# Probabilities stationary in the weighting of a graph attention kernel on eight cores

## The chip, the cores and the metric

The kernel runs on the 8 cores of one Trainium2 chip, each with its own part of the work and nothing exchanged between them. The metric is device microseconds of the slowest core. In a core, TensorE multiplies matrices (it loads one operand, the stationary one, and streams the other through, column by column; results go to PSUM, 8 banks of 512 fp32 columns), VectorE (DVE), ScalarE (ACT) and GpSimd (POOL) work elementwise, and SyncE issues the DMAs. Each engine takes its instructions in the order in which they are written and waits on semaphores.

## The reference

Two layers over 4096 nodes with 128 features and one dense 4096 x 4096 matrix `adj`. The second one is what the change touches: attention with the weights of a softmax, applied to the normalised features.

```python
h = relu(layernorm(x))
agg = adj @ h                                   # layer 0: message, then a GRU cell
x = x + gru_cell(relu(agg @ W_msg.T + b_msg), h, W_ih, W_hh, b_ih, b_hh)
h = relu(layernorm(x))                          # layer 1
norm2 = norm(h, axis=1)
cos = beta * (h @ h.T) / (norm2 @ norm2.T + EPS)
P = softmax(cos + (1.0 - adj) * NEG, axis=1)
x = x + P @ h
```

## The kernel before, in words

Each core owns 512 nodes, but computes layer 0 for all 4096 in eight groups (stages) of 512, its own group first. The matrix comes in 1 MB loads through a ring of four (`adj_ring`), two *pieces* a load, 128 pieces in all, 16 a group. A piece of the first group and the last two of every later one are multiplied in fp32 as they are (*whole*, L805); the others are split by ACT (L375) and VectorE (L571) into fp16 high and low parts, and TensorE takes three fp16 products for each half (L819 to L821). A slot of the ring is free again when the split, or for a whole piece the product, is done, and SyncE then issues the next load.

The order on every engine comes from one table of steps: slot s is piece s, and every step of a group has its slot behind the group's last piece. So a group's GRU (L825, L403 to L411, L607 to L622), the turn of its result (L792), the residual (L630), the norms (ACT L427), VectorE's chain for their inverse (L646 to L650, small instructions, each linked to the one before) and ACT's scaled values `h` (L442) run among the pieces of the next group. Then TensorE turns these values (L792, `ps<-ident,h`), ACT and VectorE take them as fp16 keys (L450, L677), and four *tiles* of 128 keys can be attended to. The last group has no pieces behind it: this stretch is called the tail.

For each tile t of 32: the product of keys and queries is three fp16 passes (L887 to L889) into one of two PSUM banks, `LOG[t % 2]`; `add_mask` on VectorE (L691) adds the mask into one of three buffers `p32`; `probs` on ACT (L454) takes the exponential; `weigh` on TensorE (L916) adds values^T x probabilities into the bank `OUT`, with the values stationary and 512 probability columns moving. The product of t waits for `add_mask` of t-2.

The softmax's denominators are the sums of the probabilities over all keys. GpSimd adds up the probabilities of the first 28 tiles into `p_sum` (L350); `add_mask` waits for it too before it overwrites a buffer. `p_sum` and the last four tiles are then multiplied by a column of ones on TensorE (`add_to_denominators`, L894, probabilities stationary, one column moving). At the end ACT takes `OUT` in two halves (L488), TensorE turns four blocks (L792, `ident,aggT`), and VectorE inverts the denominators (L743), scales and adds the residual (L746), and the result is stored (L323).

An fp32 product stands in the trace as two weight loads and two passes; a turn as one of each. If a rare case of small norms is flagged, the attention is done again by a general path; it is not taken here.

## Time and profile before

| what | before |
|---|---|
| median of three runs | 371.93 us (371.66 to 372.59) |
| the profiled execution, span of the slowest core | 366.2 us, 5.7 us less than that median |
| spans of the eight cores | 354.4 to 366.2 us |
| TensorE (PE) busy | 312.7 us, 85% |
| VectorE (DVE) busy | 279.6 us, 76% |
| ScalarE (ACT) busy | 207.7 us, 57% |
| GpSimd (POOL) busy | 40.6 us, 11%, of it 28 additions to `p_sum` 39.4 us |
| the weighting products (L916) | 64 passes, 38.8 us |

The span is from the first to the last instruction of a core. PE's matmuls are pipelined: a row's duration includes the way through the array, so the pace is read from the starts of neighbouring rows. PEld rows are weight loads. A row "x8" merges eight instructions: its duration is from the first one's start to the last one's end. "idle before <-releaser" says how long the engine had been idle and what ended it. The granted clock is given as a share of 2.4 GHz.

### The profile page before, as it was taken

Reading aid. Unit: us, or ns where it says so; the run is one execution under the profiler, and the core shown is the slowest. Engines: PE = TensorE matmul, PEld = TensorE weight load, DVE = VectorE, ACT = ScalarE, POOL = GpSimd, SP = SyncE. Lnnn points to the kernel's source line nnn. Section 1 sums busy time; section 2 is a strip of 40 time slices with the busy share of each in tenths; the row PEclk is TensorE's granted clock in tenths of the full one; section 3 lists DMA queues with packets and bytes.
Section 4 is the critical chain, followed back from the end, with each engine's and each line's share of the span. In section 5 each row is a group of like instructions: output and inputs, shape, how many; then the busy total and the mean of one; then the engine's idle time right before and its main releaser. Section 6 shows DMA issues by size and latency. Waiting matters only on the chain.

```text
span 366.2 us, 4908 instructions; the slowest of 8 cores (354.4 to 366.2 us)
## 1 busy us (share of the span) xinstructions
PE 312.7 (85%) x1133; PEld 144.8 (40%) x1133; DVE 279.6 (76%) x552; ACT 207.7 (57%) x365; POOL 40.6 (11%) x36
## 2 busy tenths in 40 slices
PE   0199929987999799989998999899989998943994
PEld 0044404443444344444444444444444444311462
DVE  3889997987788798969887989798879887176301
ACT  0639054746784588558845885588458843442300
POOL 1000000000031103110311031103110211022000
PEclk9999987999999999999999999999999999995655
DMA  5979869983799579947994799479947960000000
GB/s 129 332 278 289 283 225 286 323 316 116 236 292 339 169 211 321 328 173 243 304 337 150 238 298 340 161 235 321 336 142 267 295 242 0 1 1 0 2 0 33
DMA packets 11407, 78.68 MB, mean 215 GB/s; under 512 B 1520, under 2 KB 1520, under 8 KB 2032
## 3 DMA queue, kind: packets, MB, share of 16 engines
q1 hardware_dynamic: 11088, 78.32, 66.2%
q8 instruction: 12, 0.20, 0.2%
q14 instruction: 19, 0.16, 0.2%
q10 hardware_dynamic: 288, 0.00, 0.0%
HBM read 78.06 MB, written 0.26 MB: 214 GB/s over the span
## 4 chain that ended last, share of the span: by engine, by line
PE 33%; DVE 27%; DMA 15%; issue 11%; ACT 10%; DVEq 2%; ACTq 0%; SPq 0%
DMA adj_ring<-adj_t 15%; PE ps L825 7%; PE ps L916 4%; PE ps L819 4%; DVE hT L584 4%; DVE split_lo L571 4%; PE ps L821 4%; PE ps L820 4%; PE ps L805 4%; DVE ln_t L521 3%; ACT h L442 3%; PE ps L792 2%; ACT z L417 2%; ACT sq L427 2%; DVE ln_y L522 2%
## 5 line engine op out<-in xcount | busy, mean ns | idle before, releaser
L571 DVE SCALAR_TENSOR_TENSOR split_lo<-adj_ring,split_hi 128x1024 f16<-128x1024 f32 x98 | 121.5, 1267 | 18.4 <-ACT split_hi L375 13.7
L375 ACT ACTIVATE split_hi<-adj_ring 128x1024 f16<-128x1024 f32 x98 | 100.3, 1049 | 32.2 <-DMA adj_ring<-adj_t 29.9
L819 PE MATMUL ps<-split_hi,h_hi 128*128 128x512 f16 x196 | 75.5, 385 | 7.1 <-DVE split_lo L571 7.1
L820 PE MATMUL ps<-split_lo,h_hi 128*128 128x512 f16 x196 | 75.4, 385 | 0.0
L821 PE MATMUL ps<-split_hi,h_lo 128*128 128x512 f16 x196 | 75.1, 383 | 0.0
L805 PE MATMUL ps<-adj_ring,h 128*128 128x512 f32 x120 | 57.8, 625 | 17.2 <-ACT h L364 17.2
L350 POOL TENSOR_TENSOR p_sum<-p_sum,p 128x512 f32<-128x512 f32 x28 | 39.4, 1407 | 291.7 <-ACT p L454 291.5
L916 PE MATMUL ps<-p,h 128*128 128x512 f32 x64 | 38.8, 692 | 4.4 <-ACT p L454 4.3
L805 PEld LDWEIGHTS ps<-adj_ring,h 128*128 128x128 f32 x120 | 22.6, 199 | 40.2 <-issue 40.1
L454 ACT ACTIVATE p<-p,p_bias,logit_scale_of_keys 128x512 f32<-128x512 f32 x32 | 25.6, 805 | 17.1 <-DVE p L691 17.0
L819 PEld LDWEIGHTS ps<-split_hi,h_hi 128*128 128x128 f16 x196 | 19.4, 99 | 37.0 <-issue 20.2
L691 DVE SCALAR_TENSOR_TENSOR p<-mask_ring,mask_scale_of_keys,ps 128x512 f32<-128x512 f32 x32 | 23.6, 743 | 10.1 <-PE ps L889 7.9
L820 PEld LDWEIGHTS ps<-split_lo,h_hi 128*128 128x128 f16 x196 | 19.4, 99 | 29.4 <-issue 12.1
L821 PEld LDWEIGHTS ps<-split_hi,h_lo 128*128 128x128 f16 x196 | 19.4, 99 | 23.9 <-issue 1.4
L825 PE MATMUL ps<-msgT,wT 128*128 128x512 f32 x48 | 24.7, 595 | 0.4 <-ACT zT L407 0.3
L442 ACT ACTIVATE h<-z,h_scale 128x128 f32<-128x128 f32 x32 | 10.2, 390 | 24.3 <-DVE h_scale L650 24.3
L825 PE MATMUL ps<-hT,wT 128*128 128x512 f32 x48 | 23.2, 592 | 0.0
L792 PE MATMUL ps<-ident,h 128*128 128x128 f32 x64 | 10.3, 285 | 14.5 <-ACT h L442 14.5
L683 DVE TENSOR_TENSOR mask_ring<-mask_ring,own_max_broadcast 128x2048 f32<-128x2048 f32 x8 | 18.3, 2291 | 1.4 <-DVE mask_scale_of_keys L658 1.4
L584 DVE TENSOR_TENSOR hT<-hT,adj_ring 128x1024 f32<-128x1024 f32 x14 | 17.1, 1223 | 1.1
L364 ACT ACTIVATE h<-xs,ln_shift,ln_scale 128x128 f32<-128x128 f32 x32 | 12.6, 480 | 9.4 <-DVE ln_shift L543 9.4
L916 PEld LDWEIGHTS ps<-p,h 128*128 128x128 f32 x64 | 13.0, 216 | 11.3 <-issue 8.6
(98 smaller groups left out, 301.0 us busy)
## 6 DMA issues: line engine op xcount, KB each, us to landing
adj_ring<-adj_t SPq DMA_DIRECT2D x64, 1024.0 KB, 8.8
mask_ring<-adj_t SPq DMA_DIRECT2D x8, 1024.0 KB, 11.8
xs<-x_nodes SPq DMA_DIRECT2D x1, 1280.0 KB, 11.6
xs<-x_nodes SPq DMA_DIRECT2D x1, 512.0 KB, 7.4
wT<-weights_t SPq DMA_DIRECT2D x1, 448.0 KB, 18.4
xs<-x_nodes SPq DMA_DIRECT2D x1, 256.0 KB, 2.9
out_nodes<-x_rest SPq DMA_DIRECT2D x1, 256.0 KB, 3.0
bias<-biases ACTq DMA_DIRECT2D x1, 3.5 KB, 3.1
```

What stands on the lines that cost most here:

```text
L350: nc.gpsimd.tensor_tensor(p_sum[:, :], p_sum[:, :], p32[:, t % PB, :], ALU.add).then_inc(s_sum, 1)
L375: nc.scalar.activation(split_hi[:, splits(n) % SPLIT, :, :], piece(n), ACT.Copy, scale=A_SCALE).then_inc(s_hi, 1)
L454: nc.scalar.activation(p32[:, t % PB, :], p32[:, t % PB, :], ACT.Exp, bias=p_bias[:, :], scale=c_exp[:, t:t + 1]).then_inc(s_p, 1)
L571: nc.vector.scalar_tensor_tensor(out=split_lo[:, slot, :, :], in0=piece(n), scalar=A_SCALE, in1=split_hi[:, slot, :, :], op0=ALU.mult, op1 ...
L584: nc.vector.tensor_tensor(mx[:, :, :], before, piece(n), ALU.max).then_inc(s_mx, 1)
L691: nc.vector.scalar_tensor_tensor(out=p32[:, t % PB, :], in0=masks(t // Q)[:, t % Q, :], scalar=c_mask[:, t:t + 1], in1=LOG[t % 2], op0=ALU ...
L805: last = nc.tensor.matmul(AGG[c % 2], lhsT=h0[:, j, :], rhs=piece(n)[:, q, :], start=j == 0, stop=j == NT - 1)
L819: nc.tensor.matmul(AGG[c % 2], lhsT=h0_hi[:, j, :], rhs=hi, start=j == 0, stop=False)
L820: nc.tensor.matmul(AGG[c % 2], lhsT=h0_hi[:, j, :], rhs=lo, start=False, stop=False)
L821: last = nc.tensor.matmul(AGG[c % 2], lhsT=h0_lo[:, j, :], rhs=hi, start=False, stop=j == NT - 1)
L825: return nc.tensor.matmul(dst, lhsT=wT[:, w, :], rhs=rhs, start=start, stop=stop, skip_group_check=True)
L916: nc.tensor.matmul(OUT, lhsT=vals[:, t, :], rhs=p32[:, t % PB, :], start=t == 0, stop=t == NT - 1).then_inc(s_pv, 1)
```

## The change

The two operands of the weighting change places. The probabilities of a tile become stationary, in four blocks of 128 queries, and the tile's values move, with one more column behind them that holds `H_SCALE`, the same scale as the values. Each block's product so has 129 columns: 128 features and the denominator, with queries on the partitions, which is the layout of the output. The four results stand in halves of two banks. With that GpSimd's sum, the one-column products, ACT's copies and the four last turns are dropped, and the table of values has rows of 132 elements in place of 128. The output takes two banks, so the products of keys get one; the tail's odd tiles use the bank of the first aggregate instead.

```diff
-    h0 = sb("h0", [P, NT, D])
+    vals = sb("h0_then_values_and_ones", [P, NT, VALS])
+    h0 = vals[:, :, 0:D]
...
-    LOG = [ps[:, 5, :], ps[:, 6, :]]
-    OUT = ps[:, 7, :]
-    TURNED = [GA, GB]
+    LOG = ps[:, 5, :]
+    OUT = [ps[:, 6 + r // 2, HALF_BANK * (r % 2):HALF_BANK * (r % 2) + D + 1] for r in range(R)]
+    DENOMINATORS = ps[:, 6:8, :].rearrange("p b (r c) -> p (b r) c", c=HALF_BANK)[:, :, D]
...
+    def log_bank(t):
+
+        return AGG[0] if SLOT[t] >= NPIECE and t % 2 else LOG
+
+    def log_before(t):
+
+        return next((i for i in range(t - 1, -1, -1) if log_bank(i) is log_bank(t)), None)
...
-        nc.gpsimd.memset(ones[:, :], 1.0).then_inc(s_id, 1)
-        nc.gpsimd.memset(p_sum[:, :], 0.0).then_inc(pool_seq, 1)
-        pool.wait_ge(pool_seq, 1)
-
-        def add_up(t):
-            pool.wait_ge(s_p, t + 1)
-            if t:
-                pool.wait_ge(s_sum, t)
-            nc.gpsimd.tensor_tensor(p_sum[:, :], p_sum[:, :], p32[:, t % PB, :], ALU.add).then_inc(s_sum, 1)
-
-        for t in range(SUMMED):
-            add_up(t)
+        nc.gpsimd.memset(vals[:, :, D:D + 1], H_SCALE).then_inc(s_id, 1)
...
-        def take_weighted(used, weighted):
-            act.wait_ge(used, NT)
-            for half in (slice(0, HALF), slice(HALF, CH)):
-                nc.scalar.activation(weighted_t[:, half], OUT[:, half], ACT.Copy,
-                                     scale=1.0 / H_SCALE).then_inc(weighted, 1)
-
-        take_weighted(s_pv, s_wt)
...
                 dve.wait_ge(s_pv, t - PB + 1)
-                dve.wait_ge(s_sum, min(t - PB + 1, SUMMED))
             nc.vector.scalar_tensor_tensor(out=p32[:, t % PB, :], in0=masks(t // Q)[:, t % Q, :], scalar=c_mask[:, t:t + 1],
-                                           in1=LOG[t % 2], op0=ALU.mult, op1=ALU.add).then_inc(s_add, 1)
+                                           in1=log_bank(t), op0=ALU.mult, op1=ALU.add).then_inc(s_add, 1)
...
-        def output(turned, staged):
-
-            link(nc.vector.reciprocal(den_inv[:, :], GC[:, 0:R]))
-            for r in range(R):
-                dve.wait_ge(turned, r // 2 + 1)
-                last = nc.vector.scalar_tensor_tensor(out=o_sb[:, r, :], in0=TURNED[r // 2][:, r % 2 * P:(r % 2 + 1) * P],
+        def output(used, staged):
+
+            dve.wait_ge(used, NT)
+            link(nc.vector.reciprocal(den_inv[:, :], DENOMINATORS))
+            for r in range(R):
+                last = nc.vector.scalar_tensor_tensor(out=o_sb[:, r, :], in0=OUT[r][:, 0:D],
                                                       scalar=den_inv[:, r:r + 1], in1=x1_own[:, r, :],
                                                       op0=ALU.mult, op1=ALU.add)
...
         def logits(t):
             pe.wait_ge(s_kl, t // R + 1)
-            if t >= 2:
-                pe.wait_ge(s_add, t - 1)
+            before = log_before(t)
+            if t == 0:
+                pe.wait_ge(s_ql, 1)
+            elif before is None:
+                pe.wait_ge(s_aggT, NCH - 1)
             else:
-                pe.wait_ge(s_ql, 1)
+                pe.wait_ge(s_add, before + 1)
+            product_of_keys(log_bank(t), t).then_inc(s_log, 1)
...
+        def add_to_output(probs, t):
+
+            for r in range(R):
+                last = nc.tensor.matmul(OUT[r], lhsT=block_cols(probs, r), rhs=vals[:, t, 0:D + 1],
+                                        start=t == 0 and r % 2 == 0, stop=t == NT - 1, skip_group_check=True)
             return last
...
         def weigh(t):
             pe.wait_ge(s_p, t + 1)
-            if t == SUMMED:
-                pe.wait_ge(s_x1, NCH)
-                pe.wait_ge(s_sum, SUMMED)
-                add_to_denominators(p_sum, True, False)
-            if t >= SUMMED:
-                last = add_to_denominators(p32[:, t % PB, :], False, t == NT - 1)
-                if t == NT - 1:
-                    last.then_inc(s_dps, 1)
-            nc.tensor.matmul(OUT, lhsT=vals[:, t, :], rhs=p32[:, t % PB, :], start=t == 0, stop=t == NT - 1).then_inc(s_pv, 1)
+            add_to_output(p32[:, t % PB, :], t).then_inc(s_pv, 1)
```

TensorE in the tail, from the product of keys of tile 30 on, before (L887 to L889 are the product, L894 the one-column products, L916 the weighting):

```order
L888 MATMUL ps<-q_lo,k_hi 128x512
L889 MATMUL ps<-q_hi,k_lo 128x512
L894 MATMUL ps<-ones,p_sum 128x1 [waits probs_ready,x1_ready,probs_summed]
L894 MATMUL ps<-ones,p_sum 128x1 x3
L894 MATMUL ps<-ones,p 128x1 x4
L916 MATMUL ps<-p,h 128x512
L887 MATMUL ps<-q_hi,k_hi 128x512 [waits k_lo_ready,logits_ready]
L888 MATMUL ps<-q_lo,k_hi 128x512
L889 MATMUL ps<-q_hi,k_lo 128x512
L894 MATMUL ps<-ones,p 128x1 [waits probs_ready]
L894 MATMUL ps<-ones,p 128x1 x3
L916 MATMUL ps<-p,h 128x512
```

And the same place after (L869 to L871 are the product now, L876 the weighting):

```order
L870 MATMUL ps<-q_lo,k_hi 128x512
L871 MATMUL ps<-q_hi,k_lo 128x512
L876 MATMUL ps<-h_then_values_and_ones,p 128x129 [waits probs_ready]
L876 MATMUL ps<-h_then_values_and_ones,p 128x129 x3
L869 MATMUL ps<-q_hi,k_hi 128x512 [waits k_lo_ready,logits_ready]
L870 MATMUL ps<-q_lo,k_hi 128x512
L871 MATMUL ps<-q_hi,k_lo 128x512
L876 MATMUL ps<-h_then_values_and_ones,p 128x129 [waits probs_ready]
L876 MATMUL ps<-h_then_values_and_ones,p 128x129 x3
```

Nothing changed places: the one-column products are gone, and one product of 512 columns is four of 129.

VectorE at the end of the program before, from the last three `add_mask` (L691) to the output (L743, L746), and behind it the same place after (L669, L722, L724):

```order
L668 TENSOR_REDUCE worst_norm_inv<-ps 128x1 [waits worst_norm_inv_turned]
L669 TENSOR_SCALAR eps_counts_flag<-worst_norm_inv 128x1 [waits dve_seq]
L691 SCALAR_TENSOR_TENSOR p<-mask_ring,mask_scale_of_keys,ps 128x512 [waits products_ready,probs_used,probs_summed] x3
L743 RECIPROCAL denominators_inverted<-ps 128x4 [waits denominators_ready]
L746 SCALAR_TENSOR_TENSOR x_rest<-ps,denominators_inverted,x_own 128x128 [waits dve_seq,weighted_turned]
L746 SCALAR_TENSOR_TENSOR x_rest<-ps,denominators_inverted,x_own 128x128 [waits weighted_turned] x3
```

```order
L647 TENSOR_REDUCE worst_norm_inv<-ps 128x1 [waits worst_norm_inv_turned]
L648 TENSOR_SCALAR eps_counts_flag<-worst_norm_inv 128x1 [waits dve_seq]
L669 SCALAR_TENSOR_TENSOR p<-mask_ring,mask_scale_of_keys,ps 128x512 [waits products_ready,probs_used] x3
L722 RECIPROCAL denominators_inverted<-ps 128x4 [waits probs_used]
L724 SCALAR_TENSOR_TENSOR x_rest<-ps,denominators_inverted,x_own 128x128 [waits dve_seq]
L724 SCALAR_TENSOR_TENSOR x_rest<-ps,denominators_inverted,x_own 128x128 x3
```

The same instructions stand there; the wait for GpSimd's sum is gone, and the output waits for the last weighting itself instead of for the turns. GpSimd's own list ends after the memset of the column.

## Rows read from the trace of the kernel before

**Rows 1.** Cores: span in us, mean granted TensorE clock.
```profile
core 1: 366.2 us, clock 0.940
core 6: 363.6 us, clock 0.952
```

**Rows 2.** Waits, 100 to 325 us, core 1: total us, times, longest.
```profile
ACT split_hi L375 <- DMA adj_ring<-adj_t: 15.4, 10, 3.0
...
PE ps L792 <- ACT h L442: 8.5, 6, 1.9
```

**Rows 3.** Timeline of the sixth stage, core 1: start, us, instruction.
```profile
303.75 1.26 POOL L350 TENSOR_TENSOR p_sum<-p_sum,p 128x512 f32<-128x512 f32 x1 [4.91 <-ACT p L454]
303.85 1.19 DVE L521 TENSOR_TENSOR ln_t<-ln_t,ln_h 128x8 f32<-128x8 f32 x1
...
308.90 0.63 PE L792 MATMUL ps<-ident,h 128*128 128x128 f32 x4 [1.42 <-ACT h L442]
```

**Rows 4.** Line 521, 100 to 325 us: duration ns min/median/max, first and last start.
```profile
L521 DVE TENSOR_TENSOR ln_t<-ln_t,ln_h x18: 166/168/1202, 121.3 to 306.5; 128x8 f32<-128x8 f32 x18
```

**Rows 5.** Timeline of the last group's norms and keys, core 1.
```profile
330.51 2.84 POOL L350 TENSOR_TENSOR p_sum<-p_sum,p 128x512 f32<-128x512 f32 x2 [4.15 <-ACT p L454]
330.98 0.97 DVE L646 TENSOR_SCALAR ln_va<-n 128x4 f32<-128x4 f32 x1 [0.17 <-DVE mask_ring L683]
...
332.14 1.24 DVE L516 TENSOR_SCALAR ln_h<-ln_va 128x8 f32<-128x8 f32 x1
...
340.73 0.59 PE L887 MATMUL ps<-q_hi,k_hi 128*128 128x512 f16 x1
```

**Rows 6.** Windows of core 1: PE, PEld, DVE, ACT, POOL busy, clock, DMA.
```profile
344.43:346.54 2.11, 2.11 (x17) 2.11 (x17) 0.71 (x2) 1.52 (x2) 0.00 (x0) 0.84 0.03 8
346.54:366.30 19.76, 14.66 (x40) 8.78 (x40) 2.06 (x6) 1.47 (x3) 0.00 (x0) 0.50 0.05 16
```

**Rows 7.** Lines 894 and 916 of core 1: columns as in rows 4.
```profile
L894 PE MATMUL ps<-ones,p_sum x8: 242/250/250, 344.4 to 345.2; 128*128 128x1 f32 x8
...
L916 PE MATMUL ps<-p,h x64: 592/592/1201, 109.8 to 359.1; 128*128 128x512 f32 x64
```

**Rows 8.** Timeline, core 1: products, weighting and turns with their weight loads.
```profile
292.01 0.38 PE L888 MATMUL ps<-q_lo,k_hi 128*128 128x512 f16 x1
292.01 0.10 PEld L889 LDWEIGHTS ps<-q_hi,k_lo 128*128 128x128 f16 x1
...
292.44 1.02 PE L916 MATMUL ps<-p,h 128*128 128x512 f32 x2
...
301.51 0.57 PEld L792 LDWEIGHTS ps<-ident,h 128*128 128x128 f32 x4
...
301.72 0.60 PE L792 MATMUL ps<-ident,h 128*128 128x128 f32 x4
```

**Rows 9.** Timeline of the last four tiles and the output, core 1.
```profile
344.43 1.02 PE L894 MATMUL ps<-ones,p_sum 128*128 128x1 f32 x8 [0.31 <-ACT p L454]
...
346.54 2.06 PE L916 MATMUL ps<-p,h 128*128 128x512 f32 x2
...
349.67 1.71 PE L894 MATMUL ps<-ones,p 128*128 128x1 f32 x8
...
351.23 2.05 PE L916 MATMUL ps<-p,h 128*128 128x512 f32 x2
...
358.06 2.06 PE L916 MATMUL ps<-p,h 128*128 128x512 f32 x2
...
361.51 1.13 DVE L746 SCALAR_TENSOR_TENSOR x_rest<-ps,denominators_inverted,x_own 128x128 f32<-128x128 f32 x4 [3.02 <-PE ps L792]
```

**Rows 10.** Timeline, core 1: `add_mask` of tile 2, product of tile 3.
```profile
112.63 0.74 DVE L691 SCALAR_TENSOR_TENSOR p<-mask_ring,mask_scale_of_keys,ps 128x512 f32<-128x512 f32 x1
...
114.99 0.38 PE L887 MATMUL ps<-q_hi,k_hi 128*128 128x512 f16 x1
```

**Rows 11.** Timeline of the one-column products of core 6.
```profile
347.51 1.02 PE L894 MATMUL ps<-ones,p_sum 128*128 128x1 f32 x8 [0.31 <-ACT p L454]
...
349.29 1.87 PE L916 MATMUL ps<-p,h 128*128 128x512 f32 x2
```

More of the change, by code:

```diff
@@ L22 @@
 WHOLE = 2
+VALS, HALF_BANK = D + 4, 256
 GROUPS = ((0, 4), (4, 12), (12, 32))
@@ L147, in build_program @@
     p32 = sb("p32", [P, PB, CH])
-    p_sum = sb("p_sum", [P, CH])
     den_inv = sb("denominators_inverted", [P, R])
     q_nodes = sq
-    weighted_t, o_sb = aggT, x1_rest
+    o_sb = x1_rest
     norm_row, factor = mx_t, tT
@@ L441, in h1_values @@
             for r in range(R):
-                last = nc.scalar.activation(vals[:, R * g + r, :], z1[:, r, :], ACT.Copy, scale=h_scale[:, r:r + 1])
+                last = nc.scalar.activation(vals[:, R * g + r, 0:D], z1[:, r, :], ACT.Copy, scale=h_scale[:, r:r + 1])
             last.then_inc(s_h1, 1)
@@ L871, in keys @@
                 for r in range(R):
-                    last = turn(block_cols(LOG[1], r), q_nodes[:, r, :])
+                    last = turn(block_cols(LOG, r), q_nodes[:, r, :])
                 last.then_inc(s_qps, 1)
@@ L876, in keys @@
             for r in range(R):
-                last = turn(block_cols(GB, r), vals[:, R * g + r, :])
+                last = turn(block_cols(GB, r), vals[:, R * g + r, 0:D])
             last.then_inc(s_kps, 1)
@@ L938, in _ @@
                 for r in range(R):
-                    last = turn(block_cols(LOG[0], r), block_cols(mx_t, r))
+                    last = turn(block_cols(LOG, r), block_cols(mx_t, r))
                 last.then_inc(s_mps, 1)
@@ L943, in _ @@
                 for r in range(R):
-                    last = turn(block_cols(LOG[1], r), m_rep[:, r, :])
+                    last = turn(block_cols(LOG, r), m_rep[:, r, :])
                 last.then_inc(s_mbps, 1)
@@ L975, in _ @@
             for r in range(R):
-                last = turn(block_cols(LOG[1], r), m_rep[:, r, :])
+                last = turn(block_cols(AGG[0], r), m_rep[:, r, :])
             last.then_inc(s_gnps, 1)
```

57 lines of the change are left out of this document (14 added, 43 removed).

## The prediction, made before the changed kernel ran

> **What bounds the kernel now.** I read the spans of the cores first. Core 1 is the slowest at 366.2 us, core 6 is next at 363.6 [rows 1]; the median of the runs is 371.93, so 5.7 us lie outside the span. I make the sum on core 1 and look at core 6 at the end, since the slowest core sets the time.
>
> TensorE is busy for 85% of the span. Between 100 and 311 us, six stages of about 36 us each, it runs without a gap except once per stage: before the turn of the keys (L792) it waits for ACT's values (L442), 8.5 us in six waits on core 1 [rows 2]. What makes it wait is a chain of small VectorE instructions for the inverse norms (L646 to L650). The reader is to see one thing in it: the first L521 takes 1.19 us where its median is 0.17 [rows 4]. It starts 0.1 us after GpSimd's addition to `p_sum` and ends within 0.03 us of that addition's end, and TensorE's keys turn follows at 308.90 after 1.42 us of idling [rows 3]. The line has 18 instructions in the six stages, maximum 1202 [rows 4]. Five of the stages have one long L521, and the fourth has a long L522 in its place.
>
> After 322 us there are no pieces left to hide anything. The same chain stalls twice in the last group (L646 0.97 us, L516 1.24 us, ending with GpSimd's two additions), and the last four tiles' products cannot start before their keys are ready; the first of them, L887, starts at 340.73 [rows 5]. From there TensorE sets the end, with a granted clock of 0.50 from 346.54 on, the lower of its two levels, 1.2 GHz [rows 6].
>
> **Part 1: the weighting itself.** Before, a tile is two passes of 512 columns that start 0.43 us apart (1.02 us for two with one of 592 ns [rows 7, 8]), 0.86 us. After, it is four products in two passes each: eight weight loads of fp32 probabilities and eight passes of 129 columns. Two things bound the pace of such a pass. The load: the sums of the probabilities load the same fp32 blocks, and eight passes with one column take 1.02 us of which one takes 0.25 (the same pass has a median of 250 ns), so they start 0.11 us apart [rows 7, 9]. The columns: 129/512 of 0.43 is 0.108 us. If load and columns overlap, the pace is the larger, 0.112, and a tile takes 8 x 0.112 = 0.90 us, 0.04 more than before. If not, it is 0.112 + 0.108 = 0.22 and a tile takes 1.76 us, 0.90 more. Rows nearest to it: the fp16 load for L889 starts together with L888's product at 292.01 and the columns go on at full pace (two products in the 0.43 us to 292.44); four turns of 128 fp32 columns, whose four loads take 0.57 us beside them, take 0.60 us (three starts and one whole turn of 0.27), so they start 0.11 apart, the columns' own time [rows 8]. Loads are hidden there. What no row shows is a load as long as the columns that are to hide it. I take overlap, since the turns are the nearest, and keep the other end. At half the clock the columns take 2 x 0.108 = 0.216 us a pass, 1.73 us for a tile against 2 x 0.86 before: no change.
>
> The Trainium skill's page "TensorE: Matmul & The Clock Gate" (Part 3, The mechanism) says that a weight load overlaps with running matmuls only when it targets another row group; these loads use the whole array, so by it the pace would be the sum of both. The trace's fp16 loads and turns disagree with that reading [rows 8]. By it the time would be that of the second rival below.
>
> In the stages, 24 tiles x 0.04 = 1 us of extra work falls on a TensorE that has 8.5 us of waits; with Part 2 taking 6 of these, the remaining 2.5 hide it on core 1. Taken at 0 to +1, I use 0.2.
>
> **Part 2: GpSimd's additions go**, all 28, and with them the stalls. In each of six stages the chain to the keys gets 1.03 us shorter (1.19 - 0.17), and the wait it ends is 1.4 us on average. What is late next: the same loads and splits arrive as before, and the load that refills the ring in the next stage is released by the two whole pieces right behind the keys' turn, so it moves forward with it. The DMA wait that ACT has in the stages (15.4 us in ten waits [rows 2]) is measured from that release and does not grow. So 6 x 1.03 = 6.2 us, less the 0.2: 6.0. Bounds: where a wait is under 1.03, only that much goes; and 0 if the stage is really paced elsewhere (first rival). In the last group the chain has no cover at all: 0.97 - 0.17 and 1.24 - 0.17 make 1.9 us, all on the path.
>
> `add_mask` also loses its wait for `probs_summed`; it never ended last there, so 0. The same for the memsets at the start, 0.
>
> **Part 3: one bank for the products of keys.** Among the pieces, the product of tile t now waits for `add_mask` of t-1, not t-2. In the narrowest case, tile 3, `add_mask` of tile 2 ends at 113.37 and the product starts at 114.99 [rows 10]: 1.6 us to spare. If VectorE were 1.6 us later there, TensorE with all the pieces behind it would wait. Cost 0, with VectorE freed of stalls rather lengthened. In the tail the product alternates between bank 5 and the first sum's bank, two as before, so 0.
>
> **Part 4: the end.** Gone are five groups of eight one-column passes. On core 1: from 344.43 to 346.54, 2.11 us, for the first two groups, and 349.67 to 351.23, 1.56, for each of the three others [rows 9]. That is 2.11 + 3 x 1.56 = 6.8 us, and TensorE is busy without a gap there. What could be late next is the last tile's own chain (product, `add_mask`, exp: 0.75 + 0.81 and two hand-overs, about 1.8 us); the weighting of tiles 29 and 30 stands between (2 x 1.7 at the lower clock, 2 x 0.9 at the upper) and covers it, at the upper clock just. I take 6.8, bound 6.3.
>
> Behind the last product (358.06 + 2.06 = 360.12): now ACT's halves, four turns, then VectorE until 361.51 + 1.13 = 362.64 [rows 9], 2.5 us. After: hand-over 0.1, reciprocal 0.18 and a link 0.1, and the same four instructions, at 1.13 us: 1.5. It saves 1.0.
>
> **Sum on core 1:** 6.0 + 1.9 + 6.8 + 1.0 = 15.7, span 350.5. **Core 6:** its clock is at the upper level in more of the tail; the groups take 1.78 us for the first two (347.51 to 349.29), and 0.8 to 1.1 for each of the others at the pace of 0.11 [rows 7, 11], 4.5 in all. Stages 5.8 if they go as on core 1, chain 1.9, end 0.8: 13.0, span 350.6. The two meet, so the slowest core is at about 350.6, and with 5.7 outside I predict **356.5 us**.
>
> **The clock as a bound.** On core 1 the granted clock has a mean of 0.84 over the first two one-column groups, so it fell while they ran, and is 0.50 from there to the end [rows 6]. Without these groups it may stay up: TensorE's remaining work from 340.73 on is some 12 us at the lower and some 8 at the upper level, so a slowest core at the upper level ends 3 us sooner, 353; a core like 6 that falls to the lower one, 3 us later, 359.5.
>
> **Rivals.**
> First: the keys' wait is not what paces the stages, but the DMA ring is (ACT waits 15.4 us for loads [rows 2], more than TensorE waits in all). Then a shorter chain is given back as a later wait for loads, and only the tail's 1.9 + 6.8 + 1.0 = 9.7 remain: 362 us. For it: the rate of loads would have to rise by 3%. Against: loads are released by the very event that moves. Chance 0.17.
> Second, on the other side: fp32 loads of 0.11 us are not hidden under 129 columns. Every pass takes 0.22 instead of 0.112. In each stage TensorE has 4 x 0.90 = 3.6 us more to do, less its wait of 1.4: +2.2, 13 us in six. The last tiles add five times 0.9 at the upper or 1.7 at the lower clock, 4.5 to 8.5. Less 9.7: +8 to +12, some **381 us**. It decides from about 0.19 us a pass; below that the change still gains. For it: no row shows a load of this length under so few columns. Against: every load that the trace shows is hidden. Chance 0.12.
> Third: all terms come and the clock stays up on every core, and the stage gains more than the waits show: under 352 us. Chance 0.11.
> The forecast has 0.60.
>
> **How the numbers follow.** Range: 352 to 363.5 holds the forecast with its clock bounds (353 to 359.5) and the first rival (362), and leaves out the second and third. A measurement of this kernel can tell 0.3%, about 1.1 us, from no change. Faster: 0.60 + 0.17 + 0.11 = 0.88, less 0.01 for a pace in between that meets zero; slower: 0.12; same: 0.01.
>
> **What would show it.** The eight passes of a tile start 0.11 us apart at the upper clock (0.22 at the lower), not 0.22. L521 has a maximum near 170 ns. The keys' wait sums to 2 to 3 us in the stages instead of 8.5, and the first product of tile 28 starts near 332.8 on a core like core 1. From the end of the last weighting to VectorE's last instruction it is 1.5 us. It is wrong if tiles take over 1.2 us, if the stages stay at 36 us with the stalls gone (then look at ACT's wait for loads), or if TensorE waits for `add_mask` before the product of keys among the pieces.

## The result and the profile after

| what | before | after |
|---|---|---|
| median (range) of five runs each on one chip | 371.93 us (371.60 to 372.59) | 351.11 us (350.37 to 352.81) |
| ratio, with its 95% interval | | 0.9504 (0.9459 to 0.9550) |
| the profiled execution: time, slowest span | span 366.2 us | 352.81 us, span 351.2 us |
| PE / DVE / POOL busy | 312.7 / 279.6 / 40.6 us | 302.0 / 267.5 / 0.8 us |

Some executions of a kernel here run in a slower state, in which the cores of one die show a lower clock; ratios and intervals leave these out, medians and ranges do not.

The change is worth 4.5 to 5.4%. The median lies 5.4 us below the predicted 356.5 and 0.9 us below the low end of the range. On another chip the same kernel gave 350.34 us (349.50 to 350.59, six runs) beside 367.76 for the kernel before, a ratio of 0.9555 (0.9499 to 0.9611).

First the cores of the changed kernel, as in [rows 1]: span and mean granted TensorE clock.

```profile
core 0: 348.5 us, clock 0.966
...
core 6: 341.5 us, clock 0.972
core 7: 351.2 us, clock 0.966
```

Two things differ from [rows 1]. No core has a mean clock of 0.94 or 0.95 any more; and the time, 352.81 us, is only 1.6 us more than the slowest span.

Then the weighting itself, the two lines of L876 on core 7 (duration ns min/median/max, as in rows 4) and one tile of it in the timeline with what comes behind it, against [rows 7, 8]:

```profile
L876 PEld LDWEIGHTS ps<-h_then_values_and_ones,p x256: 186/192/338, 113.4 to 346.3; 128*128 128x128 f32 x128
L876 PE MATMUL ps<-h_then_values_and_ones,p x256: 273/275/554, 113.6 to 346.4; 128*128 128x129 f32 x128
```

```profile
292.98 1.08 PEld L876 LDWEIGHTS ps<-h_then_values_and_ones,p 128*128 128x128 f32 x8
293.19 1.05 PE L876 MATMUL ps<-h_then_values_and_ones,p 128*128 128x129 f32 x8
...
294.08 0.38 PE L795 MATMUL ps<-split_hi,h_hi 128*128 128x512 f16 x1
...
336.58 1.93 PE L876 MATMUL ps<-h_then_values_and_ones,p 128*128 128x129 f32 x8
...
338.40 0.59 PE L869 MATMUL ps<-q_hi,k_hi 128*128 128x512 f16 x1
```

From the first pass at 293.19 to the next product at 294.08 it is 0.89 us for eight passes, 0.111 us each: the row's 1.05 us holds the way of the last one through the array. At the lower clock it is (338.40 - 336.58) / 8 = 0.23 at most. Eight loads (1.08 us from the first start to the last end) and eight passes (1.05 us) lie beside each other with only the first load's 0.21 us ahead: the loads are hidden under the columns.

Next VectorE's chain for the norms. The line that had a maximum of 1202 ns in [rows 4] is L500 now (over the whole span here, 33 instructions):

```profile
L500 DVE TENSOR_TENSOR ln_t<-ln_t,ln_h x33: 162/167/179, 7.0 to 333.0; 128x8 f32<-128x8 f32 x27, 128x4 f32<-128x4 f32 x3, 128x20 f32<-128x20 f32 x3
```

And the waits from 90 to 310 us (total us, times, longest), first on core 1, the counterpart of [rows 2], then on core 7:

```profile
ACT split_hi L363 <- DMA adj_ring<-adj_t: 17.4, 7, 3.7
...
PE ps L768 <- ACT h_then_values_and_ones L430: 2.6, 5, 0.9
```

```profile
ACT split_hi L363 <- DMA adj_ring<-adj_t: 21.1, 13, 3.5
...
PE ps L768 <- ACT h_then_values_and_ones L430: 3.7, 6, 1.3
```

On core 1 TensorE's wait before the turn of the keys fell from 8.5 to 2.6 us, and ACT's wait for loads grew from 15.4 to 17.4 us. In the mean of the eight cores the first went from 7.4 to 2.7 us and the second from 10.8 to 16.6. Core 7 alone can't be held against [rows 2]: in the trace of before its two waits were 5.6 and 4.2 us. That the longer wait for loads costs nothing is shown below, by the kernel that weighs two tiles twice.

Last the tail of core 7, against [rows 5, 9]:

```profile
330.49 0.17 DVE L625 TENSOR_SCALAR ln_va<-n 128x4 f32<-128x4 f32 x1 [0.17 <-DVE mask_ring L662]
...
333.64 0.17 DVE L629 TENSOR_SCALAR h_scale<-ln_y 128x4 f32<-128x4 f32 x1 [0.17 <-DVE ln_y L501]
...
341.82 1.13 PE L876 MATMUL ps<-h_then_values_and_ones,p 128*128 128x129 f32 x8
...
343.44 1.95 PE L876 MATMUL ps<-h_then_values_and_ones,p 128*128 128x129 f32 x16
...
345.58 1.13 PE L876 MATMUL ps<-h_then_values_and_ones,p 128*128 128x129 f32 x8 [0.19 <-ACT p L442]
346.82 0.18 DVE L722 RECIPROCAL denominators_inverted<-ps 128x4 f32<-128x4 f32 x1 [2.29 <-PE ps L876]
347.10 1.13 DVE L724 SCALAR_TENSOR_TENSOR x_rest<-ps,denominators_inverted,x_own 128x128 f32<-128x128 f32 x4
```

The last weighting ends at 345.58 + 1.13 = 346.71 and VectorE at 348.23, 1.5 us later. The first product of tile 28 starts at 338.40, so its way to the last weighting takes 8.3 us, where core 1 needed 360.12 - 340.73 = 19.4. Two windows of core 7, as in [rows 6] (PE, PEld, DVE, ACT, POOL busy, clock, DMA):

```profile
327.50:341.20 13.70, 7.77 (x28) 5.44 (x29) 7.51 (x25) 5.16 (x17) 0.00 (x0) 0.50 0.00 1
341.20:346.71 5.51, 5.32 (x38) 4.19 (x36) 2.27 (x4) 2.85 (x4) 0.00 (x0) 1.00 0.00 0
```

After the waits of the tail's chain the clock is at its lower level (1.2 GHz, 0.50) on every core, as before; then it rises and stays at the upper level (2.4 GHz) until the last weighting. In the trace of before, four cores kept it there and four fell again in or just behind the first one-column products; three of these four rose once more before the end, core 1 did not. From the start of tile 28 to the end of the last weighting the eight cores took 11.9 to 12.5, 14.2 (three) and 19.4 us (core 1) before and take 7.7 to 8.3 us now.

### The profile page after: what moved, and what is told of

Same layout as the page of the kernel before. It is cut to its first block, busy times and chain, and to the rows that moved or that the text cites. A ratio compares the mean times of both kernels' runs of the same rounds, so it can differ in the third digit from the quotient of the medians.

```text
span 351.2 us, 5078 instructions; the slowest of 8 cores (341.5 to 351.2 us)
## 1 busy us (share of the span) xinstructions
PE 302.0 (86%) x1281; PEld 156.5 (45%) x1281; DVE 267.5 (76%) x552; ACT 207.1 (59%) x363; POOL 0.8 (0%) x7
## 4 chain that ended last, share of the span: by engine, by line
PE 29%; DVE 24%; DMA 23%; issue 11%; ACT 10%; DVEq 1%; ACTq 0%; SPq 0%
DMA adj_ring<-adj_t 20%; PE ps L801 5%; DVE split_lo L550 4%; PE ps L781 4%; DVE hT L563 4%; PE ps L795 4%; PE ps L797 4%; PE ps L796 4%; PE ps L876 3%; DMA xs<-x_nodes 3%; ACT h_then_values_and_ones L430 3%; PE ps L768 2%; ACT z L405 2%; ACT split_hi L363 2%; ACT sq L415 2%
## 5 line engine op out<-in xcount | busy, mean ns | idle before, releaser
L550 DVE SCALAR_TENSOR_TENSOR split_lo<-adj_ring,split_hi 128x1024 f16<-128x1024 f32 x98 | 117.2, 1222 | 25.9 <-ACT split_hi L363 21.9
L781 PE MATMUL ps<-adj_ring,h_then_values_and_ones 128*128 128x512 f32 x120 | 58.1, 628 | 18.9 <-ACT h_then_values_and_ones L352 18.9
L781 PEld LDWEIGHTS ps<-adj_ring,h_then_values_and_ones 128*128 128x128 f32 x120 | 22.8, 201 | 42.0 <-issue 41.8
L876 PEld LDWEIGHTS ps<-h_then_values_and_ones,p 128*128 128x128 f32 x256 | 34.7, 200 | 11.9 <-issue 9.0
L876 PE MATMUL ps<-h_then_values_and_ones,p 128*128 128x129 f32 x256 | 35.7, 285 | 4.9 <-ACT p L442 4.8
L795 PEld LDWEIGHTS ps<-split_hi,h_hi 128*128 128x128 f16 x196 | 19.4, 99 | 30.9 <-issue 14.0
L797 PEld LDWEIGHTS ps<-split_hi,h_lo 128*128 128x128 f16 x196 | 19.4, 99 | 23.8 <-issue 1.3
L796 PEld LDWEIGHTS ps<-split_lo,h_hi 128*128 128x128 f16 x196 | 19.4, 99 | 23.4 <-issue 6.2
L669 DVE SCALAR_TENSOR_TENSOR p<-mask_ring,mask_scale_of_keys,ps 128x512 f32<-128x512 f32 x32 | 23.7, 744 | 5.6 <-PE ps L871 3.8
L430 ACT ACTIVATE h_then_values_and_ones<-z,h_scale 128x128 f32<-128x128 f32 x32 | 10.2, 390 | 15.6 <-DVE h_scale L629 15.6
L352 ACT ACTIVATE h_then_values_and_ones<-xs,ln_shift,ln_scale 128x128 f32<-128x128 f32 x32 | 12.6, 480 | 11.4 <-DVE ln_shift L522 11.4
L662 DVE TENSOR_TENSOR mask_ring<-mask_ring,own_max_broadcast 128x2048 f32<-128x2048 f32 x8 | 18.3, 2291 | 1.3 <-DVE mask_scale_of_keys L637 1.3
L405 ACT ACTIVATE z<-x_rest,mean_neg 128x128 f32<-128x128 f32 x28 | 8.9, 390 | 15.1 <-DVE mean_neg L618 15.1
L768 PE MATMUL ps<-ident,h_then_values_and_ones 128*128 128x128 f32 x64 | 10.3, 285 | 7.1 <-ACT h_then_values_and_ones L430 7.1
## 6 DMA issues: line engine op xcount, KB each, us to landing
mask_ring<-adj_t SPq DMA_DIRECT2D x8, 1024.0 KB, 11.8
```

What stands on the lines that cost most here:

```text
L430: last = nc.scalar.activation(vals[:, R * g + r, 0:D], z1[:, r, :], ACT.Copy, scale=h_scale[:, r:r + 1])
L550: nc.vector.scalar_tensor_tensor(out=split_lo[:, slot, :, :], in0=piece(n), scalar=A_SCALE, in1=split_hi[:, slot, :, :], op0=ALU.mult, op1 ...
L669: nc.vector.scalar_tensor_tensor(out=p32[:, t % PB, :], in0=masks(t // Q)[:, t % Q, :], scalar=c_mask[:, t:t + 1], in1=log_bank(t), op0=AL ...
L781: last = nc.tensor.matmul(AGG[c % 2], lhsT=h0[:, j, :], rhs=piece(n)[:, q, :], start=j == 0, stop=j == NT - 1)
L795: nc.tensor.matmul(AGG[c % 2], lhsT=h0_hi[:, j, :], rhs=hi, start=j == 0, stop=False)
L796: nc.tensor.matmul(AGG[c % 2], lhsT=h0_hi[:, j, :], rhs=lo, start=False, stop=False)
```

## The experiments

Three sets of runs, each on one chip with the kernel before beside it (medians 368.88, 369.27 and 367.76 us). Ratios are to that kernel, with 95% intervals. "Last whole piece" is the start of the last product of L805 (L781 after), the end of the stages; it is a mean over eight cores of a profiled execution. Within one execution the cores differ by up to 11 us in it, so a mean is good to about 1 us: the four traces here whose stages are those of before (one of them with one bank for the products of keys) have 309.9 to 310.8, the five whose stages are those of the changed kernel 304.6 to 306.2. A difference of two ratios carries both their intervals, some 3.6 us.

### The two kernels again

Neither has an edit.

> The kernel of before, unchanged, for its spans. The prediction put 5.7 us outside the span (371.93 less 366.2); in the five runs of the changed kernel the time is 1.6 us over the slowest span. Theory: 1.6 us is all that lies outside, and the profiled execution of before was some 4 us quicker than its timed ones, whose slowest core has a span of about 370 us; with that, some core's tail is slower by its clock. Rival: 5.7 us lie outside for this kernel, and slowest spans are near 366. Either way the time is the same as before, ratio 1.00.

> The changed kernel, unchanged, on the chip of the three others: 17 to 20 us faster than before, and what a4_kept_warm_again is held against.

The kernel before: 368.78 us (367.99 to 370.79). Its profiled execution took 367.99 us, and its cores show where that comes from:

```profile
core 4: 357.5 us, clock 0.965
core 5: 366.4 us, clock 0.953
core 6: 366.0 us, clock 0.942
core 7: 354.8 us, clock 0.969
```

The slowest span is 366.4, so 1.6 us lie outside it, not 5.7. In all recorded executions of every kernel, the time is 1.5 to 1.7 us over the slowest span. So the profiled execution that the prediction was made on had been some 4 us quicker than the timed ones (366.2 + 1.6 = 367.8 against 371.93). The expectation also had the slowest core at about 370 us; in the four executions here it had 366.4 to 369.1. Cores 5 and 6 are slow in two ways: core 5 ended its stages 7 us later than most (last whole piece at 318.1, the others 306.6 to 311.4), core 6 needed 18.5 us instead of 12 for the last four tiles, and core 3 (span 365.6) 18.2. The time of the kernel before is that of whichever core has the worst sum of the two. The changed kernel: 350.34 us, last whole piece at 304.8, the last four tiles in 7.8 to 8.3 us on all cores.

### Only the additions go

```diff
-        nc.gpsimd.memset(p_sum[:, :], 0.0).then_inc(pool_seq, 1)
...
-        for t in range(SUMMED):
-            add_up(t)
+        nc.gpsimd.memset(p_sum[:, :], 1.0).then_inc(s_zeroed, 1)
...
-                dve.wait_ge(s_sum, min(t - PB + 1, SUMMED))
...
-                pe.wait_ge(s_sum, SUMMED)
+                pe.wait_ge(s_zeroed, 1)
```

The denominators then lack the probabilities of the first 28 tiles.

> Part 2 alone: the kernel of before without GpSimd's 28 additions and without every wait for them; p_sum is set to 1 once, so the denominators lack the first 28 tiles' probabilities and the output is not the reference's. TensorE's instructions stay as they were. Theory (keys' wait paces the stages): VectorE's stalls of 1.0 us go, the keys' wait in the stages falls by 4 to 6 us in all, the tail's chain by 1.9: 6 to 8 us faster, 364 to 366. Rival (the loads pace them): only the tail's 1.9, 370.

358.75 us, ratio 0.9752 (0.9646 to 0.9858): -9.1 us by the ratio. Last whole piece at 304.4, 6.0 us before that of the unchanged kernel in the same set (310.4), and from there to the first product of tile 28 28.5 us instead of 30.1. The last four tiles still take 12.0 to 12.3 us on six cores and 18.3 and 19.6 on two, which set the time:

```profile
core 0: 356.4 us, clock 0.941
core 1: 351.5 us, clock 0.971
...
core 5: 359.4 us, clock 0.943
```

So Part 2 is real, it is the size that was worked out in the stages, and cores still lose the clock in the tail without it.

### The additions put back into the changed kernel

```diff
+        nc.gpsimd.memset(p_sum[:, :], 0.0).then_inc(pool_seq, 1)
...
+        for t in range(SUMMED):
+            add_up(t)
...
+                dve.wait_ge(s_sum, min(t - PB + 1, SUMMED))
```

> The changed kernel with GpSimd's 28 additions and add_mask's wait for them put back (nobody reads the sum). Theory: the stalls of 1.0 us are back in every stage and two in the last group, the keys' wait grows from 3.5 to 8 or 9 us, 5 to 8 us slower than the changed kernel, 356 to 359. Rival: 1.9 us slower, 353.

359.11 us, ratio 0.9762 (0.9681 to 0.9843), 7.6 us more than the changed kernel by the ratios of 0.9762 and 0.9555, which are from two chips. Last whole piece at 309.5 (4.7 later than the 304.8 of the changed kernel), 30.1 us to tile 28. The stall is back at its old place, here in the sixth stage of core 4:

```profile
305.19 1.27 POOL L353 TENSOR_TENSOR p_sum<-p_sum,p 128x512 f32<-128x512 f32 x1 [4.79 <-ACT p L457]
305.28 1.20 DVE L515 TENSOR_TENSOR ln_t<-ln_t,ln_h 128x8 f32<-128x8 f32 x1
```

All eight cores have eight such instructions, together 8.1 us longer than their usual 0.17 us, as in the kernel before. The last four tiles take 7.9 to 8.5 us, so the tail's clock does not hang on GpSimd.

### What of an addition is it: its length, or the wait?

Two kernels. The first keeps all 28 additions and every wait, but adds four columns of 512; the sum is then not that of the denominators, in the second kernel neither.

```diff
-        nc.gpsimd.memset(p_sum[:, :], 0.0).then_inc(pool_seq, 1)
+        nc.gpsimd.memset(p_sum[:, :], 1.0).then_inc(pool_seq, 1)
...
-            nc.gpsimd.tensor_tensor(p_sum[:, :], p_sum[:, :], p32[:, t % PB, :], ALU.add).then_inc(s_sum, 1)
+            nc.gpsimd.tensor_tensor(p_sum[:, 0:4], p_sum[:, 0:4], p32[:, t % PB, 0:4], ALU.add).then_inc(s_sum, 1)
```

> Which of the two that b1_no_adds took away counts, the additions or add_mask's wait for them: the kernel of before with every wait, and GpSimd adding 4 columns of a tile in place of 512 (p_sum starts at 1; the output is not the reference's). Theory (VectorE is held up for as long as GpSimd's addition runs): a short addition holds it up shortly, no VectorE instruction of the norms' chain over 0.4 us, and nearly the whole gain of b1_no_adds, 7 to 9 us. Rival (the wait for the sum counts): within 2 us of before.

359.76 us, ratio 0.9811 (0.9727 to 0.9894), and no stalled instruction on any core. GpSimd's operation and VectorE's line, core 7:

```profile
L350 POOL TENSOR_TENSOR p_sum<-p_sum,p x28: 198/200/548, 100.3 to 324.1; 128x4 f32<-128x4 f32 x28
...
L521 DVE TENSOR_TENSOR ln_t<-ln_t,ln_h x33: 163/167/179, 6.6 to 326.4; 128x8 f32<-128x8 f32 x27, 128x4 f32<-128x4 f32 x3, 128x20 f32<-128x20 f32 x3
```

Last whole piece at 303.7, tile 28 28.2 us later. So the waits between the engines cost nothing that shows; what an addition holds up it holds up by its own length. The second kernel replaces the addition by a copy of one operand:

```diff
-            nc.gpsimd.tensor_tensor(p_sum[:, :], p_sum[:, :], p32[:, t % PB, :], ALU.add).then_inc(s_sum, 1)
+            nc.gpsimd.tensor_copy(p_sum[:, :], m_bc[:, :]).then_inc(s_sum, 1)
```

> Whether any work of GpSimd on 128x512 holds VectorE up or only the addition with its two inputs: the kernel of before with a copy of a constant table in place of each addition (the output is not the reference's). Theory (two inputs each on both engines are what collide): the chain's instructions with two inputs still wait for a copy's end, since a copy reads as well; stalls as long as the copy, a gain in proportion to its shorter time. Rival: no stall at all during copies, and the gain of b1_no_adds.

362.68 us in the profiled execution, beside a median of 367.76 for the kernel before. Its four executions took 360.75 to 396.14 us, so there is no ratio for it, and only its profile is used. Core 3, the line of the copies, then the tail:

```profile
L350 POOL COPY p_sum<-own_max_broadcast x28: 613/629/981, 100.7 to 327.5; 128x512 f32<-128x512 f32 x28
```

```profile
326.58 1.55 POOL L350 COPY p_sum<-own_max_broadcast 128x512 f32<-128x512 f32 x2 [4.81 <-ACT p L454]
327.06 0.32 DVE L646 TENSOR_SCALAR ln_va<-n 128x4 f32<-128x4 f32 x1 [0.17 <-DVE mask_ring L683]
327.49 0.17 DVE L515 TENSOR_SCALAR ln_y<-ln_va 128x8 int32<-128x8 int32 x1
327.57 0.59 DVE L516 TENSOR_SCALAR ln_h<-ln_va 128x8 f32<-128x8 f32 x1
328.26 0.17 DVE L520 TENSOR_TENSOR ln_t<-ln_y 128x8 f32<-128x8 f32 x1
```

The same instructions stall as in [rows 5], but L516 takes 0.59 us and not 1.24, and ends at 328.16, with the second copy (326.58 + 1.55 = 328.13). The stalled L521 of each stage takes 0.52 us where it took 1.20. All stalls of a core add up to 2.8 us instead of 8.1, the last whole piece is at 306.4, between 304.4 without additions and 310.4 with them, and tile 28 starts 28.75 us after it.

### Only one bank for the products of keys

```diff
+    def log_bank(t):
+
+        return AGG[0] if SLOT[t] >= NPIECE and t % 2 else LOG[0]
...
+                pe.wait_ge(s_add, before + 1)
...
-            nc.tensor.matmul(LOG[t % 2], lhsT=k_hi[:, kt], rhs=q_hi[:, :], start=True, stop=False)
+            nc.tensor.matmul(log_bank(t), lhsT=k_hi[:, kt], rhs=q_hi[:, :], start=True, stop=False)
...
```

> Part 3 alone: the kernel of before with one bank for the products of keys among the pieces and the first sum's bank for odd tiles in the tail, all else as it was. Theory: 1.6 us to spare at the narrowest, so no change, ratio 0.997 to 1.003. Rival: on a core whose VectorE is late TensorE waits for add_mask, and the time grows by 1 us or more.

368.01 us, ratio 0.9985 (0.9927 to 1.0042), ten runs. Last whole piece at 310.8. Part 3 costs nothing that can be measured, and not more than about 1.5 us.

### Only four of the five one-column groups go

The denominators then lack the last four tiles.

```diff
-        nc.gpsimd.memset(p_sum[:, :], 0.0).then_inc(pool_seq, 1)
+        nc.gpsimd.memset(p_sum[:, :], 1.0).then_inc(pool_seq, 1)
...
                 pe.wait_ge(s_sum, SUMMED)
-                add_to_denominators(p_sum, True, False)
-            if t >= SUMMED:
-                last = add_to_denominators(p32[:, t % PB, :], False, t == NT - 1)
-                if t == NT - 1:
-                    last.then_inc(s_dps, 1)
+                add_to_denominators(p_sum, True, True).then_inc(s_dps, 1)
```

> The one-column products alone: the kernel of before with only the group on p_sum, without the four groups on the last four tiles (their probabilities are missing from the denominators, and p_sum starts at 1, so the output is not the reference's). 32 passes go, 3.6 us at the upper clock. Theory (they also bring the clock down): from tile 28's product to the last weighting every core takes 8.5 to 10 us, where cores of before took 12 to 18.5, the spread between cores shrinks, and the slowest core gains 5 to 8 us: 361 to 364 on the last chip. Rival (the clock falls for other reasons): some cores still fall to 0.5 before the end, and the gain is 3.6 us, 365.

361.03 us, ratio 0.9863 (0.9763 to 0.9963): -5.1 us, with an interval from -1.4 to -8.8. More telling is the profile. Tile 28 to the last weighting takes 8.8 to 9.5 us on all cores, where it was 11.9 to 19.4, and on every core the clock, once risen, stays at its upper level to the last weighting. Core 3, the slowest:

```profile
346.92 1.02 PE L894 MATMUL ps<-ones,p_sum 128*128 128x1 f32 x8 [0.31 <-ACT p L454]
347.80 1.10 PE L912 MATMUL ps<-p,h 128*128 128x512 f32 x2
...
349.39 1.88 PE L912 MATMUL ps<-p,h 128*128 128x512 f32 x4
...
351.60 1.10 PE L912 MATMUL ps<-p,h 128*128 128x512 f32 x2 [0.33 <-ACT p L454]
```

The two passes of 512 columns for a tile took 2.05 to 2.06 us in [rows 9]; they take 1.10 here. The other executions agree: in the four of this kernel no core's mean clock is under 0.956, while in the seven of the kernel before on the same chip 16 of 56 are 0.95 or less.

### The one-column groups put back into the changed kernel

```diff
+        def one_column(probs, first):
+
+            for r in range(R):
+                nc.tensor.matmul(GC[:, r:r + 1], lhsT=block_cols(probs, r), rhs=vals[:, 0, D:D + 1], start=first and r == 0,
+                                 stop=False, skip_group_check=True)
...
+            if t == NT - R:
+                pe.wait_ge(s_x1, NCH)
+                one_column(p32[:, t % PB, :], True)
+            if t >= NT - R:
+                one_column(p32[:, t % PB, :], False)
             add_to_output(p32[:, t % PB, :], t).then_inc(s_pv, 1)
```

> The same undone: the changed kernel with five groups of one-column products before the weightings of the last four tiles (nobody reads them). 40 passes of 0.11 us make 4.5 us at the upper clock. Theory: on some cores the clock falls to 0.5 while they run and the tail takes up to 18 us, so the slowest core is 7 to 11 us slower than the changed kernel. Rival: the clock stays up and every core is 4.5 us slower.

357.32 us, ratio 0.9740 (0.9656 to 0.9824): 6.8 us more than the changed kernel by the ratios of 0.9740 and 0.9555. The cores fall into two groups. On 0, 2, 4 and 7 the clock stays up and the last four tiles take 11.8 to 12.5 us; on 1, 3, 5 and 6 it falls to the lower level and they take 18.2 to 19.4. Core 6 is one of the latter, first two windows and then its weighting in the timeline (L876 are the one-column products here, L882 the weighting):

```profile
333.50:337.00 3.50, 2.91 (x19) 1.70 (x18) 2.51 (x5) 1.98 (x3) 0.00 (x0) 0.99 0.00 0
337.00:355.90 18.90, 14.52 (x65) 13.52 (x64) 2.06 (x6) 1.17 (x2) 0.00 (x0) 0.50 0.05 17
```

```profile
335.66 2.36 PE L876 MATMUL ps<-h_then_values_and_ones,p 128*128 128x1 f32 x16 [0.20 <-ACT p L442]
337.89 2.07 PE L882 MATMUL ps<-h_then_values_and_ones,p 128*128 128x129 f32 x8
...
344.45 1.71 PE L876 MATMUL ps<-h_then_values_and_ones,p 128*128 128x1 f32 x8
346.02 2.07 PE L882 MATMUL ps<-h_then_values_and_ones,p 128*128 128x129 f32 x8
```

TensorE has no gap from 335.66 on, and still its granted clock falls while the sixteen one-column passes run. The groups cost twice: their own time, some 4 us at the upper clock (12.2 against 8.1 us), and where the clock falls some 6 to 7 us more. In all four executions a core or more falls (8 of 32 have a mean clock of 0.95 or less); in the changed kernel's eleven executions no core is under 0.96.

Why four cores fell and four did not was not tried, but the traces separate them. Seven kernels here have all five groups, 56 cores in their traces. The clock fell again on the 32 cores whose first one-column pass started 0.74 to 2.28 us after the clock had risen. It held on the 24 where that pass started at most 0.65 us or at least 2.37 us after the rise. In the kernel above with one group of eight passes, three cores lie in the same stretch (0.75, 1.61 and 2.10 us) and hold the clock. So whether a core falls goes with when the passes come behind the rise, which differs from core to core, and with how many there are. No run varied either by itself.

### Two tiles of each stage weighed twice

The second weighting of a tile doubles its part of the sums.

```diff
+            if t < NT - 2 * R and t % R in (1, 2):
+                add_to_output(p32[:, t % PB, :], t)
```

> What paces the stages now: the changed kernel with the weighting of two tiles in each of six stages (tiles 1, 2 of every four, up to 23) done twice, so those keys count twice and the output is not the reference's. 96 more passes of 0.112, 1.8 us a stage. Theory: the changed kernel's TensorE waits only 0.5 us a stage for the keys, so it is the bound: 1.3 us a stage more, 7 to 9 us slower than the changed kernel. Rival: the loads pace the stages now (ACT waits 21 us for them): 0 to 3 us slower.

358.71 us as the median of four (357.58 to 379.83), ratio 0.9745 (0.9664 to 0.9826): 7.0 us over the changed kernel by the ratios. Twelve more tiles of eight passes are 12 x 0.89 = 10.7 us of work; the last whole piece starts 7.7 to 9.0 us later (at 313.8 against 306.1 and 304.8 in the two traces of the changed kernel). In exchange the keys' waits are gone but one (core 1, waits from 90 to 318 us):

```profile
PE ps L768 <- ACT h_then_values_and_ones L430: 0.7, 1, 0.7
```

So all of the added work but the 2 to 3 us that filled waits comes out as time: with the stalls gone, TensorE paces the stages, not the loads, and a pace of 0.22 us a pass would have come out as time as the second rival said.

### A filler that keeps the clock up before the last tiles

22 fp16 products into a bank that nobody reads, twelve ahead of the weighting of tile 26 and ten ahead of the tail's turn of keys. The output stays the reference's.

```diff
+            if s == NPIECE + LAST_STEP["keys turned"]:
+                keep_busy(10)
...
+                if WEIGH_AT[s] == NT - R - 2:
+                    keep_busy(12)
                 weigh(WEIGH_AT[s])
```

> The changed kernel with 22 fp16 products of 512 columns that nobody reads, 12 before the weighting of tile 26 and 10 before the last turn of keys, where TensorE idles and the clock falls to 0.5. If the clock stays up, the turn, the weighting of tile 27 and the first products of tiles 28 and 29 run at full pace: the row starts show 1.5 to 2.5 us less from the turn to tile 28's weighting, 349 to 350 against 351. Rival: the fillers hold up the turn of the keys by more than that and the time is the same or 1 to 2 us slower.

> The changed kernel with the 22 fillers, the same as a4_kept_warm. There, the last weighting ended 35.7 us after the last whole piece on most cores, and 36.8 in the changed kernel: theory, 1.0 us faster than the changed kernel (0.3%). Rival: what the fillers save is taken back by their own time on the slowest core, no difference.

349.48 us (349.19 to 350.73, ratio 0.9508, 0.9453 to 0.9564), and again 349.08 (346.95 to 351.29, ratio 0.9524, 0.9457 to 0.9591) beside 350.34 for the changed kernel on the same chip. It does keep the clock: core 4 of the second run, and under it the same window of the changed kernel in that set.

```profile
325.00:345.00 20.00, 13.37 (x75) 9.23 (x75) 9.92 (x32) 7.01 (x16) 0.00 (x0) 0.91 0.01 1
```

```profile
325.00:345.00 20.00, 13.08 (x65) 9.71 (x65) 10.37 (x32) 7.94 (x20) 0.00 (x0) 0.66 0.01 1
```

But it wins little: from the last whole piece to the last weighting 36.4 to 36.5 us on seven cores (35.8 on the eighth) against 36.3 to 36.8. In the first run it was 35.7 us on six cores and 36.4 and 36.5 on two. In that stretch the chain on VectorE and ACT sets the pace, not TensorE: the way from the last whole piece to its start and its own length are the same with and without fillers (20.6 and 3.3 us). It is 1.3 us by the medians on one chip with ranges that overlap, so a gain is likely but not settled.

## Why the prediction was right, and where it was not

**The weighting (Part 1): right.** 0.111 us a pass against the 0.112 worked out from the one-column rows, 0.89 us a tile against 0.90. A load is hidden under columns of its own length, so the second rival has no ground. By the sentence of the Trainium skill's page "TensorE: Matmul & The Clock Gate" (Part 3, The mechanism) that a load overlaps only for another row group, a pass would have been the sum; the trace of this kernel disagrees at 256 passes. The same section also lets a load run ahead into a background weight buffer, and with that the trace agrees. The turns were the right rows to choose by. What it costs in the stages is less clear: 0.2 us of the 1 us of extra work was to remain, and the two kernels without stalls but with the old weighting end their stages at 303.7 and 304.4 us, 1.2 us in the mean before the five with the new one. That is near the upper bound of 1, and within what such means differ by.

**The additions (Part 2): right in the main, one step wrong.** 6.0 us were foreseen for core 1's stages; taking the additions away alone moved the end of the stages by 6.0 us in the mean, and putting them back by 4.7. The net of both parts in the changed kernel is 5.2 us between the means of the four and of the five traces (310.4 and 305.3), 3.8 within the first pair of traces (309.9 - 306.1). The keys' wait was to be 2 to 3 us and is 2.6 on core 1. In the tail 1.9 us were foreseen: the chain from L646 to `h_scale` indeed shrank from 336.01 - 330.98 = 5.03 to 333.64 - 330.49 = 3.15, 1.9 less, but from the last whole piece to tile 28 it was only 1.6 less, on all cores; 0.3 us were lost ahead of the chain (20.3 us to its start became 20.6). These 0.3 us go with `add_mask`'s wait for the sum, which was priced at 0: the way is 20.3 us in every trace that has GpSimd's operations and the wait, also with four columns or copies, and 20.6 in every one without; by which path is open. The step that was wrong is that ACT's wait for loads does not grow. It grew, from 15.4 to 17.4 us on core 1 and from 10.8 to 16.6 in the mean of the cores, and cost nothing, as the kernel with doubled tiles shows. So the first rival, loads as the pace, falls.

**One bank (Part 3): right**, 0.9985 with nothing left to explain.

**The end (Part 4): the term that was mis-sized.** It priced the one-column groups on core 1 by their own length at the lower clock, 6.8 us, and left everything else at that clock. Core 1 went from 19.4 us for this stretch to 8.1 (334.3 to 342.4): 11.3 us. What is missing, 4.5 us, is the rest of the work, which now runs at the upper clock. The prediction saw the fall over these groups, wrote it down as a bound of 3 us and gave "the clock stays up on every core" 0.11 as its third rival. That is what happened: removing four groups alone keeps the clock up on eight of eight cores, and putting five groups back loses it on four. The row to weigh was [rows 6]: a clock of 0.84 over a stretch in which PE was busy without a gap, and 0.50 behind it, was evidence of a cause, and the cause was being removed. Behind the last weighting 1.5 us was right; from VectorE's end to the span's end it is 3.0 us instead of the 3.6 of before, with the store of core 1 landing in 2.4 us where it took 3.0. This was taken as unchanged, and why it is shorter stays open.

**The time outside the span: wrong.** "5.7 us outside" is 1.6. The other 4.1 were the distance between one profiled execution and its timed neighbours, and nothing was argued for carrying them over to the changed kernel. The cores of those timed runs aren't recorded, so what made them slower than their profile stays open. In the executions of before that took over 369 us in the sets above, the slowest core has a mean clock of 0.943 or less, as cores have whose clock falls in the tail. No core of the changed kernel falls so, and its six runs on one chip lie within 1.1 us.

**The sum, core by core.** The slowest span was to be 350.6; it is 348.7 to 351.2 over five runs, 349.5 in the median. So 4.1 of the miss of 5.4 us is the offset and 1.1 the span; the last 0.2 is a slip, since 350.6 and 5.7 make 356.3 and not 356.5. That the sum met the span within 1.1 us was in part luck. Core 1 went from 366.2 to 346.9, 19.3 us where 15.7 were worked out: 4.5 more from the tail's clock (11.3 against 6.8), 0.6 from the store, 0.3 less from the chain, and 1.2 less from the stages (last whole piece from 310.7 to 305.8, 4.8 against 6.0). The slowest core is another one, core 7, whose stages ended at 309.9 where the eight cores' mean is 306.1. The first product of tile 28 on core 1 starts at 334.3, not 332.8. With tails alike on all cores, what is left of the spread is the end of the stages, 300.9 to 309.9.

Together: the forecast's mechanism held in Parts 1 and 3 and in the main in Part 2, and every part had the right sign. The steps that failed are Part 4's clock (6.8 us priced, 11.3 measured on core 1) and the offset (5.7 us added, 1.6 measured), and with them the measured time lies under the stated range. What came was the third rival's clock with the forecast's stages.

## What to carry to other kernels

Ask of an operand swap what each pass costs when loads and columns are as long as each other; here they hid each other fully, and a reduction (the denominators) came for one column more. Small products with very few columns can cost more than their time: here 40 of them near the end took the clock from what followed on some cores, and eight did not. Elementwise work on GpSimd that looks free at 11% busy is to be priced by the VectorE instructions it stops, not by its own idle time. And subtract a run's own span from its own time before adding "the rest" to a sum.

## What was not expected of the hardware

VectorE's smallest instructions wait out a whole operation of GpSimd: 128 x 8 elements took 1.20 us beside an addition of 1.27 us, and 0.52 us beside a copy of 0.61 us. The length follows GpSimd's instruction and not VectorE's, and a copy, which reads one operand, does it too (on all eight cores, eight times each); beside operations of 0.20 us the longest took 0.18 us. The Trainium skill's page "SBUF — State Buffer" (Who interferes with whom) has the two engines share a pair of ports that one instruction holds to its end while the other is fully blocked; the trace agrees (the stalled instruction ends within 0.03 us of GpSimd's). That L646 and L516, which read one operand, stall just as L521 with two is in the traces as well; by that section such an instruction can be held where it runs in a mode with two ports, and no run here shows which mode it ran in.

The granted clock fell in a stretch without a gap on TensorE: 16 fp32 one-column passes from 335.66 on and 0.50 from 337.00 to the end (core 6 of the kernel with the groups put back), on four of eight cores of one execution, while the other four kept the upper level through the same instructions. What separates them in 56 traced cores is the time from the clock's rise to the first of these passes. And 22 filler products that keep it at the upper level in the tail bring about 1 us at most, since the tail's products wait for the chain ahead of them.
